# A two-layer graph convolution: loads of first nodes once a lap, the bias at the change of layers, and other shares of rows fetched one by one

## What was changed

- VectorE loads the eight first nodes of a lap by one set of loads, straight from `base_sb`; before, it loaded one packed value for each group and took it apart.
- The bias of layer 1 is added to `x_sb` by two operations of 13 and 12 blocks at the start of layer 1; before, block by block in layer 0's laps.
- SyncE fetches 36 rows a lap in layer 0 and 38 in layer 1 (before: 32), for laps 4, 7, 11, 14, 17, 21, and in layer 1 also 24 (before: 4, 8, 12, 16, 20, 24 in both). It clears four blocks of sums by one DMA, six in all (before: 24).
- ScalarE fetches a row behind each of the eight activations of a group, 32 a lap, for five tiles a layer (before: six of eight, 24 a lap, four tiles). It loads 16 row starts ahead of a group's wait; before, between two activations.
- At the end of layer 0 TensorE spreads the sources of layer 1's first lap before the branch on the irregular flag, and VectorE builds the first two one-hot pieces there. TensorE's fill-in transposes at the start of layer 1 are gone; 12 stand at the end of each layer, with a wait for a block to be staged. SyncE loads the flag before it waits for the stores.
- The checks of the edges' regularity move to every second lap from 8 to 18 (before: laps 3 to 8). The path for irregular edges, which these inputs don't take, reads its rows and sums in another way.

The core of the diff:

```diff
-ROWWISE_LAPS = (4, 8, 12, 16, 20, 24)
-ROWWISE_PER_LAP = 32
-ACT_ROW_LAPS = (8, 13, 18, 24)
+ROWWISE_LAPS = ((4, 7, 11, 14, 17, 21), (4, 7, 11, 14, 17, 21, 24))
+ROWWISE_PER_LAP = (36, 38)
+CLEARED_BLOCKS = 4
+ACT_ROW_LAPS = (8, 12, 16, 20, 23)
 ACT_ROWS_FROM = 2
+ACT_ROWS_PER_GROUP = 2 * GROUP
...
-            return (l * len(ROWWISE_LAPS) + i) % 2
+            return (l * len(ROWWISE_LAPS[0]) + i) % 2
+
+        def clears_so_far(b):
+
+            return (b + 1) // CLEARED_BLOCKS
...
-                for row in range(first, min(first + count, P * len(ROWWISE_LAPS))):
+                for row in range(first, min(first + count, P * len(ROWWISE_LAPS[l]))):
...
-                if fin is regular_finish[0]:
-
-                    sp.dma_start(sums_of[:, :, ds(b * P, P)], zeros[:, :].rearrange("p (r n) -> p r n", r=R)
+                if fin is regular_finish[0] and (b + 1) % CLEARED_BLOCKS == 0:
+
+                    first = b + 1 - CLEARED_BLOCKS
+                    sp.dma_start(sums_of[:, :, first * P:(b + 1) * P],
+                                 zeros[:, None, 0:CLEARED_BLOCKS * P].to_broadcast([P, R, CLEARED_BLOCKS * P])
...
-                    gather_rowwise(l, 0, 2 * ROWWISE_PER_LAP)
+                    gather_rowwise(l, 0, 2 * ROWWISE_PER_LAP[l])
                     for b in range(LAST):
-                        gather_rowwise(l, (b + 2) * ROWWISE_PER_LAP, ROWWISE_PER_LAP)
+                        gather_rowwise(l, (b + 2) * ROWWISE_PER_LAP[l], ROWWISE_PER_LAP[l])
...
+                flag = flag_value(sp) if fin is regular_finish[l] else None
                 sp.wait_ge(fin["stored"], 16 * BLOCKS)
+                return flag
...
-            fetched, starts = [0, 0], []
+            fetched, loaded, starts = [0, 0], [0, 0], []
+
+            def load_starts(l, lap):
+
+                if lap >= ACT_ROWS_FROM and loaded[l] < P * len(ACT_ROW_LAPS) and len(starts) < ACT_ROWS_PER_GROUP:
+                    starts.extend(row_starts(mybir.EngineType.Activation, act_row_index, loaded[l] // P, loaded[l] % P,
+                                             INDEX_RUN))
+                    loaded[l] += INDEX_RUN
...
-                    if not starts:
-                        starts.extend(row_starts(mybir.EngineType.Activation, act_row_index, i, p, INDEX_RUN))
                     fetch_row(act, l, starts.pop(0), act_rows, i % 2, p, act_rows_fetched[l][i])
...
-                    fetch_rows(l, g // SLOTS, k >= 2)
+                    fetch_rows(l, g // SLOTS, 1)
...
+                load_starts(l, g // SLOTS)
                 act.wait_ge(windows_summed[l], g - SLOTS + 1)
                 place_index(l, g, s)
...
+                    place_cols(1, 0)
                     for s in range(SLOTS):
                         place_index(1, s, s)
...
-            def bias_own_rows(b):
-
-                nc.vector.tensor_tensor(x_sb[:, b * F:(b + 1) * F], x_sb[:, b * F:(b + 1) * F], b_sb[1][:, :], ALU.add
-                                        ).then_inc(x_biased, 1)
-
-            def window_cols(g):
-                both = dve.value_load(first_nodes[0:1, ds(g, 1)], min_val=0, max_val=NODE_UNIT * N_NODES - 1)
-                return [both % NODE_UNIT, both // NODE_UNIT]
-
-            def add_window(l, g, s, j, cols):
+            def bias_own_rows(blocks):
+
+                own = x_sb[:, blocks.start * F:blocks.stop * F].rearrange("p (b f) -> p b f", f=F)
+                nc.vector.tensor_tensor(own, own, b_sb[1][:, None, :].to_broadcast([P, blocks.stop - blocks.start, F]),
+                                        ALU.add).then_inc(x_biased, 1)
+
+            def window_cols(lap):
+
+                windows = slice(lap * SLOTS * PER, min((lap + 1) * SLOTS, GROUPS) * PER)
+                _, firsts = nc.values_load_multi_w_load_instructions(
+                    base_sb[0:1, windows], engines=[mybir.EngineType.DVE], min_val=0, max_val=N_NODES - 1,
+                    skip_runtime_bounds_check_because="the first edge's destination node, a row of the result")
+                return list(firsts)
...
-                its_sums = sums_of[:, :, ds(cols[j], NODES_IN_WINDOW)]
+                its_sums = sums_of[:, :, ds(firsts[g * PER + j - firsts_from[0]], NODES_IN_WINDOW)]
...
+            def next_firsts(lap):
+                firsts[:] = firsts[-2:] + window_cols(lap) if lap > 0 else window_cols(lap)
+                firsts_from[0] = lap * SLOTS * PER - (PER if lap > 0 else 0)
...
-                if MATMUL_FROM[l] == 0:
-                    for q in range(PIECES - 1):
+                    for q in range(len(HALVES), PIECES - 1):
+                        if q == len(HALVES):
+                            dve.wait_ge(params_loaded, 96)
+                            bias_own_rows(HALVES[0])
                         build_piece(l, 0, q)
-                if l == 1:
-
-                    dve.wait_ge(regular_finish[0]["sums_released"], 16 * LAST)
+                    bias_own_rows(HALVES[1])
+
+                    dve.wait_ge(regular_finish[0]["sums_released"], 16 * clears_so_far(LAST - 1))
                     dve.wait_ge(last_sums_cleared, 1)
-                    dve.wait_ge(x_biased, BLOCKS)
+                    dve.wait_ge(x_biased, len(HALVES))
...
-                    cols = window_cols(g + 2)
-                    after = window_cols(g + 3)
                     piece(lap + 1, 2)
                     piece(lap + 1, 3)
-                    add_windows(l, g + 2, 2, cols)
+                    add_windows(l, g + 2, 2)
                     first_split(g + 2)
-                    add_window(l, g + 3, 3, 0, after)
+                    add_window(l, g + 3, 3, 0)
                     piece(lap + 1, 4)
-                    add_window(l, g + 3, 3, 1, after)
+                    next_firsts(lap + 1)
+                    add_window(l, g + 3, 3, 1)
...
                 result_block(l, fin, LAST - 1, other_block_ps)
+                if l == 0:
+
+                    for q in range(len(HALVES)):
+                        build_piece(1, 0, q)
                 result_block(l, fin, LAST, turned_ps)
...
-                            with if_irregular(pe):
-                                pe.wait_ge(parts_again, BLOCKS)
...
-                if matmul_lap(l, 0):
-                    if l == 1:
-                        staged(0, regular_finish[0], LAST - 2)
-                        fill_in(FILL)
-                    spread_sources(l, 0)
-                    if l == 1:
-                        fill_in(FILL // 2)
...
+                staged(l, fin, LAST - 2)
+                fill_in(FILL // 2)
                 sum_last_window(l)
...
                 relations(l, fin, LAST, turned_ps)
+                if l == 0:
+
+                    spread_sources(1, 0)
```

More of the change, by code:

```diff
@@ L105, in gnn_kernel @@
         base_sb = sb("base_sb", [P, WINDOWS], i32)
-        first_nodes = sb("first_nodes", [P, GROUPS], i32)
         ew_sb = sb("ew_sb", [P, TILES])
@@ L141, in gnn_kernel @@
         gathered = sb("gathered", [P, SLOTS, GROUP, F])
-        rowwise_index = sb("rowwise_index", [len(ROWWISE_LAPS), P], i32)
+        rowwise_index = sb("rowwise_index", [len(ROWWISE_LAPS[1]), P], i32)
         rowwise_rows = sb("rowwise_rows", [P, 2, F])
@@ L153, in gnn_kernel @@
         edge_select = sb("edge_select", [P, BCOLS])
+        again_rows = sb("again_rows", [P, F])
         window_ps = [ps(f"window_ps{k}") for k in range(2)]
@@ L187, in gnn_kernel @@
         act_rows_fetched = [[sem(f"act_rows_fetched{l}_{i}") for i in range(len(ACT_ROW_LAPS))] for l in range(2)]
-        rowwise_gathered = [[sem(f"rowwise_gathered{l}_{i}") for i in range(len(ROWWISE_LAPS))] for l in range(2)]
+        rowwise_gathered = [[sem(f"rowwise_gathered{l}_{i}") for i in range(len(ROWWISE_LAPS[l]))] for l in range(2)]
         std_set = sem("std_set")
@@ L236, in gnn_kernel @@
         edge_added = sem("edge_added")
+        again_taken = sem("again_taken")
         def finish_sems(tag):
@@ L246, in gnn_kernel, with flag_value @@
         block = ctx.enter_context(nc.Block())
+        def flag_value(eng):
+            eng.wait_ge(flag_ready, 1)
+            return eng.value_load(irregular_flag[0:1, 0:1], min_val=0, max_val=1)
         def if_irregular(eng):
-            eng.wait_ge(flag_ready, 1)
-            return eng.If(eng.value_load(irregular_flag[0:1, 0:1], min_val=0, max_val=1) != 0)
+            return eng.If(flag_value(eng) != 0)
         LAST = BLOCKS - 1
         SPLIT_LATER = LAPS - 3
-        NODE_UNIT = N_NODES
-        assert NODE_UNIT * N_NODES <= 1 << 24 and PER == 2
+        assert PER == 2
         LAST_TILES = FULL_TILES - (GROUPS - 1) * GROUP
@@ L287, in rowwise, with rowwise_so_far @@
         def rowwise(l, lap, s):
-            return s == 0 and lap in ROWWISE_LAPS
+            return s == 0 and lap in ROWWISE_LAPS[l]
         def row_by_act(l, lap, s):
             return s == 0 and lap in ACT_ROW_LAPS
-        def rowwise_so_far(lap):
```

(98 more changed lines are left out.)

## The program it belongs to

```python
def _rgcn_conv(x, src, dst, edge_type, edge_weight, W, root, bias):
    xj = x[src]
    m = jnp.zeros((xj.shape[0], W.shape[2]), dtype=x.dtype)
    for r in range(W.shape[0]):
        mask = (edge_type == r).astype(x.dtype)[:, None]
        m = m + mask * (xj @ W[r])
    m = m * edge_weight[:, None]
    out = jax.ops.segment_sum(m, dst, num_segments=x.shape[0])
    return out + x @ root + bias
...
ew = (edge_weight - edge_weight.min()) / (edge_weight.max() - edge_weight.min() + 1e-08)
h = jnp.maximum(_layernorm(x), 0.0)
h = jax.nn.relu(_rgcn_conv(h, src, dst, edge_type, ew, W1, root1, b1))
h = _rgcn_conv(h, src, dst, edge_type, ew, W2, root2, b2)
return x + h
```

## Where the time went without the edit

| what | before |
|---|---|
| time, median of 3 runs | 811.39 us (810.45 to 813.66) |
| the profiled execution's own time | 809.4 us |
| its span | 807.6 us |
| PE busy | 720.7 us (89%) |
| VectorE (DVE) busy | 667.2 us (83%) |
| ScalarE (ACT) busy | 591.5 us (73%) |
| GpSimd (POOL) busy | 593.6 us (74%) |
| chain that ended last | PE 32%, issue 18%, DVE 16%, POOL 15%, SPq 6%, DMA 3%, ACT 3% |

### Its profile

One profiled execution on the slowest core, in us unless ns is written; L12 is line 12 of the kernel. 1 busy time (PEld: TensorE's weight loads), 2 busy tenths in 40 slices (PEclk: granted clock), 3 DMA queues, 4 the chain that ended last, 5 costly groups with the idle time before them and its releaser, 6 DMA issues.

```text
span 807.6 us, 22915 instructions
## 1 busy us (share of the span) xinstructions
PE 720.7 (89%) x5841; PEld 692.6 (86%) x5841; DVE 667.2 (83%) x1025; ACT 591.5 (73%) x1923; POOL 593.6 (74%) x631
## 2 busy tenths in 40 slices
PE   0489889999999999999979999999889989989896
PEld 0479888889999999999968999899889989989885
DVE  7868888889889889889548888888888888888881
ACT  8788676777877877878467777777777777777661
POOL 7777777677777777777747777777777777777773
PEclk9999999999999999999989999999999999999998
DMA  7422223223233223223222222222222222222221
GB/s 237 128 54 74 72 77 84 62 77 84 72 79 81 73 77 85 73 75 84 76 61 57 57 62 59 59 62 62 60 61 60 58 59 65 60 58 62 59 60 46
DMA packets 50810, 58.82 MB, mean 73 GB/s; under 512 B 14076, under 2 KB 39664, under 8 KB 50672
## 3 DMA queue, kind: packets, MB, share of 16 engines
q0 software_dynamic: 19968, 40.93, 19.8%
q1 hardware_dynamic: 28512, 15.60, 6.6%
q10 hardware_dynamic: 2192, 0.73, 0.4%
HBM read 46.08 MB, written 4.84 MB: 63 GB/s over the span
## 4 chain that ended last, share of the span: by engine, by line
PE 32%; issue 18%; DVE 16%; POOL 15%; SPq 6%; DMA 3%; ACT 3%; DVEq 3%; ACTq 2%; POOLq 0%
POOL gathered L401 15%; PE gather_ps L1021 13%; DVE source_onehot L746 10%; PE window_ps L976 8%; PE edge_ps L1021 5%; SPq L300 4%; DMA gathered<-rows,slot_index 3%; DVEq L717 2%; PE block_ps L1076 2%; DVE sums L728 2%; PE other_block_ps L1036 2%; SPq L303 1%; ACT select L520 1%; ACT select L512 1%; ACTq L300 1%
## 5 line engine op out<-in xcount | busy, mean ns | idle before, releaser
L401 POOL DMA_INDIRECT gathered<-rows,slot_index x608 | 575.2, 946 | 198.7 <-issue 172.3
L746 DVE TENSOR_TENSOR source_onehot<-other_block_ps,constants_sb 128x1664 fp32r<-128x1664 f32 (+1 forms) x276 | 497.5, 1817 | 38.3 <-PE other_block_ps L1036 22.4
L520 ACT ACTIVATE select<-select,weight,minus_weight 128x96 f32<-128x96 f32 x766 | 301.4, 457 | 86.0 <-issue 60.5
L1021 PE MATMUL gather_ps<-parts,source_onehot 128*128 128x256 f32 x2300 | 304.2, 285 | 8.6 <-DVE source_onehot L746 8.6
L1021 PEld LDWEIGHTS gather_ps<-parts,source_onehot 128*128 128x128 f32 x2300 | 278.9, 188 | 9.9 <-DVE source_onehot L746 9.9
L512 ACT ACTIVATE select<-constants_sb,key 128x96 f32<-128x96 f32 x766 | 226.5, 364 | 16.7 <-issue 16.7
L976 PE MATMUL window_ps<-select,gathered 128*128 128x96 f32 x1492 | 199.3, 276 | 20.0 <-DMA gathered<-rows,slot_index 13.7
L976 PEld LDWEIGHTS window_ps<-select,gathered 128*128 128x128 f32 x1492 | 184.6, 193 | 26.6 <-issue 12.1
L1021 PE MATMUL edge_ps<-parts,source_onehot 128*128 128x256 f32 x1150 | 157.2, 288 | 7.0 <-DVE parts L765 2.7
L1021 PEld LDWEIGHTS edge_ps<-parts,source_onehot 128*128 128x128 f32 x1150 | 142.1, 190 | 14.3 <-DVE source_onehot L746 10.3
L728 DVE TENSOR_TENSOR sums<-sums,window_ps 128x96 f32 x392 | 98.2, 251 | 63.0 <-DVE sums L728 31.3
(11 more groups left out here) (94 smaller groups left out, 231.2 us busy)
## 6 DMA issues: line engine op xcount, KB each, us to landing
rowwise_rows<-rows SPq DMA_DIRECT2D x1536, 0.5 KB
act_rows<-rows ACTq DMA_DIRECT2D x1024, 0.5 KB
gathered<-rows,slot_index POOLq DMA_INDIRECT x608, 2.6
sums<-zeros SPq DMA_DIRECT2D x24, 256.0 KB
x_sb<-x_blocks SPq DMA_DIRECT2D x5, 320.0 KB, 5.6
rows<-h_rows SPq DMA_DIRECT2D x5, 320.0 KB, 2.8
rows<-h_rows SPq DMA_DIRECT2D x24, 64.0 KB
out_rows<-h_rows SPq DMA_DIRECT2D x24, 64.0 KB
```

The source lines that it names most:

```text
L401: nc.gpsimd.indirect_dma_start(out=gathered[:, s, k, :], out_offset=None, in_=rows[l], in_offset=bass.IndirectOffsetOnAxis(ap=slot_index[: ...
L520: last = nc.scalar.activation(select[:, s, k, :], select[:, s, k, :], ACT.Relu, bias=weight[:, ds(g * GROUP + k, 1)], scale=minus_weight[: ...
L746: nc.vector.tensor_tensor(source_onehot[:, blocks, :], sources_ps[:, None, k * P:(k + 1) * P].to_broadcast([P, count, P]), node_id[:, bloc ...
L1021: last = nc.tensor.matmul(gather_ps[q // len(HALVES)][:, 0:PARTS * F], source_onehot[:, b, :], parts[l][:, b, :, :].rearrange("p q f -> p ...
```

## Forecast, written ahead of the run

GpSimd's stream of gathers was taken to bound the kernel. 811.4 + 15 (wait for SyncE's rows in layer 0) - 2.5 (layer 1's two gathers) - 1 = 823 us, 8 in 10 between 806.5 and 830; slower 0.65.

## Timing with the edit

The kernel now needs 5.6% more time.

The changed kernel took 856.52 us, median of 4 runs (855.69 to 857.13), against 810.92 us of the kernel before on the same chip (4 runs): a ratio of 1.0556, 95% interval 1.0527 to 1.0585. It is slower by 45.6 us. The profiled execution of after has a span of 855.2 us, that of before 807.6 us.

The account below looks back on a forecast made before the run.

Parts of the forecast that it names:

- GpSimd's gathers bound the kernel: Both layers: 608 gathers of 946 ns with 172.3 us of issue idle, 1.23 us a gather, nearly end to end.
- two fewer in layer 1 are worth 2.5 us: Layer 1: two gathers taken out of GpSimd's stream, subtracted as 2.5 us in the sum.
- SyncE had no room in layer 0: Layer 0: stores followed each other in 21 steps of 15.14 us, the last 3.8 us after its block was staged.
- 79 forecast: Start of layer 0: SyncE's first 96 rows took until 74 us, so 108 would take until about 79.
- 15.7 forecast: SyncE's step in layer 0: four more rows 1.5 us, a third load 0.3 to 0.6, fewer clears giving back about 1.1.
- 15 forecast: Layer 0: TensorE would wait some 15 us for single rows, which nothing later gives back.
- lap 17: Layer 0: this lap now needs 640 rows; TensorE, reaching it near 297 us, would wait some 15 us.
- the last row had been forecast for 313: Layer 0, lap 17: last row is the 28th behind block 14's store, 79 + 14 x 15.7 + 14 = 313 us, landing included.
- Layer 1 has no clears, and should just keep up: Layer 1: SyncE was expected to deliver its single rows in time; no wait was put into the sum.
- 0.3 to 0.6 us for one more load in layer 0: SyncE's step in layer 0: a third load of row starts would cost perhaps 0.3 to 0.6 us.
- a gain of 1.1 us a step for SyncE: Layer 0: three clears of four dropped, with part of their pause, would give back about 1.1 us.
- 1 us for the rest: VectorE's fewer loads, the bias, ScalarE's earlier row-start loads and the earlier pieces at the change of layers: 1 us together.

## Afterwards

### Why the prediction was right in its direction and wrong in its size

The prediction gave 823 us, some 12 us slower than before; the change was 45.6 us slower. The main cause of the 45.6 us is SyncE, which could not deliver its single rows in time. TensorE waited 42.9 us for them in six places, where it had waited 0.6 us before. With SyncE's 32 rows a lap and old laps put back, and all the rest of the change kept, the kernel took 815.2 us; with SyncE's part alone in the kernel before it took 851.2 us.

That GpSimd's gathers bound the kernel, and that two fewer in layer 1 are worth 2.5 us, is not shown. In the kernel before, the chain that ended last had TensorE at 32%, VectorE at 16% and GpSimd at 15%. With the new share of rows, and row starts (the rows' addresses, which SyncE loads into registers) loaded in whole runs of 16, layer 1 took 392.6 us from first gather to end, 2.6 us less than before, and it then hardly waited for rows (1.35 us). But two kernels with the same layer 1 and 32 rows a lap took 393.8 and 395.9 us there, so 2.6 us is little more than two equal layers differ by.

That SyncE had no room in layer 0 was right. The size came out right too, in part by luck. Its first 108 rows were through at 79.4 us (79 forecast), its step was 16.19 us (15.7 forecast), and TensorE's waits in layer 0 were 16.3 us in sum (15 forecast). They were not one wait at lap 17 but three, at laps 7, 14 and 17: only lap 17 had been worked out. There the wait ended at 319.2 us, where the last row had been forecast for 313, and without its waits TensorE would have come at 303 and not at 297. Both terms were 6 us short and cancelled: SyncE's step was 0.5 us longer than forecast, and TensorE's laps were longer by the large clears that are told below.

The step that failed was "Layer 1 has no clears, and should just keep up". SyncE's step there, from one store to the next, was never added up. It was 17.23 us, while a lap of layer 1 had taken (796.66 - 485.37) / 20 = 15.56 us before, and TensorE waited 26.6 us for rows there. The missing term is the loads of row starts. 38 rows are not a multiple of 16, so layer 1 made 76 loads where 56 do; the prediction had put 0.3 to 0.6 us for one more load in layer 0 and nothing in layer 1. Nor is 38 a multiple of 4, so eleven loads of layer 1 began off a multiple of 4 in the tile's row starts, and these were dear: 14 values took 3.1 us from the third place, and 1.4 us from the first. With whole loads, which change nothing else, the step of layer 1 fell by 1.03 us to 16.20, its waits to 1.35 us, and the kernel to 829.0 us. So the split loads carry 27.5 of the 45.6 us. What is left of the rows, 829.0 - 815.2 = 13.8 us, goes with the 12.9 us of waits that then remain, nearly all in layer 0. The Trainium skill's "DMA: Bandwidth & Descriptors", section "Latency and other measured facts", gives a floor of about 600 ns for such a load. This case's trace went lower: SyncE's shortest load took 0.49 us and VectorE's load of one value, in the kernel before, 0.30 us, and the measured numbers count here.

The second missed term is the large clear. The prediction counted four blocks cleared by one DMA as a gain of 1.1 us a step for SyncE. With the old rows it cost 6.1 us over the whole kernel: with clears of one block instead, 815.2 became 809.2 us. With the new rows the small clears were not run. Each clear of 1 MB made its four laps about 2 us longer, and the last of them, ahead of the last store, put GpSimd's start in layer 1 off by 2 us, where the prediction had counted on a small gain. Layer 0 ended 24.0 us later than before; the 16.3 us of waits and the 7.75 us by which the large clears lengthened it with the old rows add up to about that.

The rest of the change, with SyncE's part undone, took 809.2 us: 0.9983 of before (0.9969 to 0.9996). The first nodes loaded once a lap, the bias at the change of layers, the early pieces and ScalarE's 32 rows a lap with two gathers fewer are together a gain of some 1 us, where the prediction had 2.5 us for two gathers and 1 us for the rest. In that kernel ScalarE and its queue are 52% of the chain that ended last, where they were 5% before: its 32 single rows a lap stand there now. That this took up what the gathers gave back is likely, but no run took ScalarE's rows back alone.

### What to carry to other kernels

An engine that only issues small DMAs can bound a kernel while no busy share shows it: add up its step (rows, register loads, stores, clears) against the lap for every stage, and for every deadline, before more is put on it. Keep the count of rows a lap a multiple of the run in which their addresses are loaded, or carry what is left over; here that one edit was worth 27.5 us. Look too at where a load of several values begins: 14 values took 1.4 us from the first place and 3.1 us from the third. Fewer and larger transfers are not cheaper by themselves where another queue must issue small ones just behind them: here six clears of 1 MB cost 6.1 us more than 24 of 256 KB.

### What the runs showed of the hardware that was not expected

A register load is dear and depends on where its values begin. On SyncE it took 0.49 us at least, about 0.8 us for 8 values and 1.23 us for 16 where the first value stood at a multiple of 4 in its row, but 2.3 us for 10 values and 3.1 us for 14 where it did not, against 0.32 us from one single row's issue to the next. A store right ahead of it did not change that, but a clear did: 16 values took 1.2 us behind a store, 1.9 to 2.0 behind a clear of 256 KB and 3.4 to 3.5 behind one of 1 MB.

A clear of 1 MB on SyncE's queue stretched the issue of ScalarE's 0.5 KB rows from 0.23 to as much as 1.0 us. The Trainium skill's "Perfetto Trace Analysis", section "DMA Instruction — HWDGE (DVE, Sync)", says that the reported time of such an instruction includes the wait for the block that generates descriptors, and not the movement of data; the longer issues agree with a wait of that kind, though no run here tells it from another.

A wait of TensorE also costs something after it. The windows of after around the wait at lap 7 (columns: stretch, its length, busy us and instructions of TensorE, its weight loads, VectorE, ScalarE and GpSimd, then granted clock, DMA share and GB/s):

```profile
132.00:139.00 7.00, 4.83 (x41) 4.51 (x41) 5.87 (x8) 5.31 (x17) 4.59 (x6) 1.00 0.22 55
139.00:147.00 8.00, 0.77 (x8) 0.60 (x6) 0.00 (x0) 2.10 (x7) 2.73 (x3) 0.77 0.16 43
147.00:154.00 7.00, 6.48 (x32) 6.48 (x33) 2.60 (x4) 3.11 (x9) 2.82 (x3) 0.53 0.12 31
```

TensorE had been nearly idle for 8 us, and the next 7 us were granted a clock of 0.53, close to the lower of its two levels (1.2 of 2.4 GHz): the 25 matmuls of a gather took 5.68 us there, and 3.19 us in a lap before the change.
